# First mixture with a fixed region of rows per expert, written during the first attention

**Profiler page.** How to read it: one execution, slowest core, us unless ns; L and a number is a source line. 1 busy time by engine, 2 the same in 40 slices (tenths; PEclk the granted TensorE clock), 3 DMA queues, 4 the chain that set the end, 5 groups by cost and what they waited for, 6 DMA issues and landing times. The chain is left out here.

```text
span 1248.5 us, 23265 instructions
## 1 busy us (share of the span) xinstructions
PE 950.3 (76%) x6065; PEld 754.0 (60%) x6066; DVE 733.0 (59%) x2293; ACT 498.5 (40%) x1040; POOL 437.5 (35%) x528
## 2 busy tenths in 40 slices
PE   2948799998402999994872998888507999999883
PEld 2836577776301566663661776676406888888783
DVE  3556366664501667774965668887524666666555
ACT  1312344445101344441340555445204666666531
POOL 1030012111173244343223103344441666666643
PEclk9967899999656999997995899999756999999998
DMA  6987777883081111113776976673126676666155
GB/s 197 302 197 172 163 162 171 177 207 115 23 312 67 44 57 61 61 58 96 257 252 102 168 167 143 148 159 139 45 81 191 201 218 191 204 215 192 63 180 168
DMA packets 132464, 191.20 MB, mean 153 GB/s; under 512 B 15212, under 2 KB 110136, under 8 KB 129328
## 3 DMA queue, kind: packets, MB, share of 16 engines
q1 hardware_dynamic: 120080, 160.29, 48.5%
q0 software_dynamic: 10624, 27.80, 6.2%
q10 hardware_dynamic: 1696, 2.36, 0.6%
HBM read 109.98 MB, written 81.46 MB: 153 GB/s over the span
## 5 line engine op out<-in xcount | busy, mean ns | idle before, releaser
L1044 ACT ACTIVATE probs<-ps_p 128x512 f32<-128x512 f32 x256 | 150.6, 598 | 185.0 <-PE ps_p L760 180.5
L896 DVE TENSOR_REDUCE neg_max<-ps_s 128x2 f32<-128x512 f32 x256 | 171.3, 686 | 85.6 <-PE ps_s L732 83.8
L732 PE MATMUL ps_s<-k_stack,q_stack 65*128 65x256 f32 (+1 forms) x512 | 136.6, 366 | 27.2 <-DMA q_stack<-qd 21.1
L760 PE MATMUL ps_p<-q_stack,k_stack 128*128 128x256 f32 x512 | 126.5, 332 | 0.0
L732 PEld LDWEIGHTS ps_s<-k_stack,q_stack 65*128 65x128 f32 (+1 forms) x512 | 98.3, 214 | 38.6 <-issue 21.3
L2187 POOL DMA_INDIRECT expert_parts<-ye,sum_row x96 | 105.5, 1099 | 25.1 <-issue 25.1
L760 PEld LDWEIGHTS ps_p<-q_stack,k_stack 128*128 128x128 f32 x512 | 99.7, 195 | 10.9
L1262 POOL TENSOR_TENSOR m_rstd<-m_var,minus_half 128x2 f32<-128x2 f32 x16 | 11.4, 713 | 269.0 <-DVE m_var L1256 269.0
L1718 ACT ACTIVATE ht<-ps_m0ht,m_ln 128x128 f32<-128x128 f32 x160 | 60.1, 456 | 83.8 <-PE ps_m0ht L1689 83.8
L1681 PE MATMUL ps_m0h<-m_w,xgt 128*128 x160 | 81.3, 632 | 2.4 <-issue 1.0
L1697 PE MATMUL ps_m0y<-m_w,ht 128*128 x320 | 75.9, 380 | 0.6 <-DVE ys L1756 0.4
(11 more groups left out here) (276 smaller groups left out, 2492.4 us busy)
## 6 DMA issues: line engine op xcount, KB each, us to landing
m_w<-in_m_w SPq DMA_DIRECT2D x96, 256.0 KB, 3.7
k_stack<-kd SPq DMA_DIRECT2D x96, 128.0 KB, 4.2
q_stack<-qd SPq DMA_DIRECT2D x96, 128.0 KB, 5.7
slots_in<-zero_row SPq DMA_DIRECT2D x8, 1360.0 KB, 9.0
xe<-slots_in SPq DMA_DIRECT2D x32, 272.0 KB, 2.7
kd<-k_parts SPq DMA_DIRECT2D x32, 256.0 KB, 2.6
vd<-v_ones SPq DMA_DIRECT2D x16, 512.0 KB, 3.8
qd<-q_parts SPq DMA_DIRECT2D x32, 256.0 KB, 2.7
```

The source lines that it names most:

```text
L732: last = nc.tensor.matmul(bank[:, qt], QS[u][0:rows, n, qt * P:(qt + 1) * P], KS[u][0:rows, n], start=not masked, stop=not masked or qt == ...
L760: last = nc.tensor.matmul(bank[:, kt], KS[u][:, h, kt * P:(kt + 1) * P], QS[u][:, h], start=in_rows and not masked, stop=not masked and in ...
L896: nc.vector.tensor_reduce(NMAX[u][:, :, n], ps_s[n % 2][:], AX.X, ALU.max, negate=True).then_inc(reduced, 1)
L1044: nc.scalar.activation(PT[:, h % NP], ps_p[h % 2][:], ACT.Exp).then_inc(probs_done, 1)
```

**Timings so far.**

| what | value |
|---|---|
| median of 3 runs | 1240.12 us (1239.88 to 1245.35) |
| profiled execution, its own time | 1250.2 us |
| its span in the profile | 1248.5 us |
| PE busy | 950.3 us (76%) |
| DVE busy | 733.0 us (59%) |
| ACT busy | 498.5 us (40%) |
| POOL busy | 437.5 us (35%) |
| DMA moved | 191.20 MB, mean 153 GB/s |

**Reference program.**

```python
gates = jax.nn.softmax(xf @ gate_w, axis=-1)
topw, topi = jax.lax.top_k(gates, 2)
topw = topw / jnp.sum(topw, axis=-1, keepdims=True)
combine = jnp.sum(topw[:, :, None] * jax.nn.one_hot(topi, 8), axis=1)
h = jnp.einsum('td,edh->teh', xf, w1) + b1          # w1: 8 x 256 x 512
h = gelu(_ln(h, ln1_g, ln1_b))
y = jnp.einsum('teh,ehd->ted', h, w2) + b2          # w2: 8 x 512 x 256
out = _ln(jnp.einsum('ted,te->td', y, combine) + xf, ln_g, ln_b)
```

**Patch.** Each expert gets a fixed region of N = 2048 rows in `slots_in0`, so a row's place (expert x 2048 + place among the expert's rows) is known as soon as its batch is routed. The attention's GpSimd stream writes the rows of batch b-2 (4 indirect DMAs) at the end of its turn in batch b, and those of the last two batches after the attention. The zeros written during the attention now cover the whole of the larger first table; those of the second table are written in the expert stage, one part per tile. `w2`, `b1` and `b2` are loaded by the attention's SyncE stream over the key and query stacks that are no longer read. The placing stage keeps the turning of `ln1` and a VectorE chain that works out, for each of the 40 tiles, the expert, the first row in the table and how many rows are in use. The expert stage's loads read their row from that table.

```diff
 # prepare_mixtures
-    c["slots_in0"] = p.scratch("slots_in0", [TILES0 * P, D + EXT], fp32)
+    c["slots_in0"] = p.scratch("slots_in0", [E0 * N, D + EXT], fp32)
...
-        for l in (0, 1):
-            rows = c[f"slots_in{l}"].rearrange("(b p n) d -> b p n d", b=B, p=P)
-            sp.dma_start(rows[bass.ds(b, 1)].rearrange("o p n d -> p (o n) d"),
-                         c["zero_row"][:, 0:rows.shape[3]].unsqueeze(1).broadcast_to([P, rows.shape[2], rows.shape[3]]))\
-                .then_inc(c["filled"], 16)
+    rows = c["slots_in0"].rearrange("(e b p n) d -> b p e (n d)", b=B, p=P, n=2)
+    def fill(sp, b, u, R):
+        if not isinstance(b, int) or b >= 2:
+            sp.wait_ge(R.cleared[u], use_of(b, u) * 16)
+        sp.dma_start(rows[bass.ds(b, 1)].rearrange("o p e x -> p (o e) x"),
+                     c["zero_row"][:].unsqueeze(1).broadcast_to([P, E0, 2 * (D + EXT)])).then_inc(R.cleared[u], 16)
 # attention, GpSimd
-                if exists(b, -2) and l == 1:
+                if exists(b, -2):
                     R.scatter(pool, b - 2, u)
...
-                pool.wait_ge(R.xn_kept, B + 2)
+                R.scatter(pool, B - 1, (B - 1) % 2)
+                pool.wait_ge(R.xn_copied, B)
 # attention, SyncE, after the last batch
+                load_tables(sp, p, c, shifted)
+def load_tables(sp, p, c, shifted):
+    PARTS = 4
+    sp.wait_ge(shifted, (B - 1) * H)
+    for n in range(PARTS):
+        at = slice(n * E0 // PARTS, (n + 1) * E0 // PARTS)
+        sp.dma_start(c["w2"][:, at].rearrange("p e k d -> p (e k) d"),
+                     p.dram["m0_w2"][at].rearrange("e (k p) d -> p (e k) d", p=P)).then_inc(c["tables_loaded"], 16)
+    sp.wait_ge(shifted, B * H)
+    for n, w in (("b1", H0), ("b2", D)):
+        sp.dma_start(c["m0_" + n][:].rearrange("p e w -> p (e w)"), across_partitions(p.dram["m0_" + n], E0 * w))\
+            .then_inc(c["tables_loaded"], 16)
+    sp.wait_ge(c["tables_loaded"], (PARTS + 2) * 16)
 # Routing.place, first layer
-                nc.vector.tensor_reduce(self.POS[:, :, at], self.picked[:], AX.X, ALU.add)
-                for k in range(K):
-                    ins = nc.vector.tensor_copy(self.HOT[:, k, at], self.hot[:, k])
+            then(nc.vector.tensor_reduce(self.pos[:], self.picked[:], AX.X, ALU.add))
+            then(nc.vector.scalar_tensor_tensor(self.slotf[:], self.idxf[:], float(N), self.pos[:], ALU.mult, ALU.add))
...
+            ext = self.xn[u][:, :, D:D + 1 + 2 * K]
+            nc.vector.tensor_copy(ext[:, :, 0:1], self.c["token"][:, at].unsqueeze(2))
+                nc.vector.tensor_copy(ext[:, :, 1:2], self.idxf[:, 1].unsqueeze(2))
+            then(nc.vector.tensor_copy(self.slot[u][:], self.slotf[:]))
 # place_first: the loads of w2, b1, b2 and the 32 indirect DMAs are gone; VectorE:
+            together(nc.vector.tensor_scalar(cnt_i[:], c["carry"][:], float(P - 1), None, ALU.add),
+                     nc.vector.tensor_scalar(region[:], count[:, 0:E], float(N), None, ALU.mult))
+            together(nc.vector.tensor_scalar(cnt_i[:], cnt_i[:], 7, None, ALU.arith_shift_right))
+            together(nc.vector.tensor_copy(ends[0][:], cnt_i[:]))
+            for n in range(3):
+                far = 1 << n
+                together(nc.vector.tensor_copy(ends[n + 1][:, 0:far], ends[n][:, 0:far]),
+                         nc.vector.tensor_tensor(ends[n + 1][:, far:], ends[n][:, far:], ends[n][:, :E - far], ALU.add))
+            together(nc.vector.tensor_tensor(starts[:], ends[3][:], ends[0][:], ALU.subtract),
+                     nc.vector.tensor_tensor(past[:], per_tile(count[:]), per_expert(ends[3][:]), ALU.is_ge))
+            together(nc.vector.tensor_reduce(TEF[:], past[:], AX.X, ALU.add),
+                     nc.vector.scalar_tensor_tensor(limit[:], starts[:], float(P), c["carry"][:], ALU.mult, ALU.add),
+                     nc.vector.scalar_tensor_tensor(offset[:], starts[:], float(-P), region[:], ALU.mult, ALU.add))
+            together(nc.vector.tensor_tensor(mine[:], per_tile(TEF[:]), per_expert(count[:, 0:E]), ALU.is_equal),
+                     nc.vector.tensor_scalar(TE[:], TEF[:], float(E - 1), None, ALU.min))
+            together(nc.vector.tensor_tensor(offsets[:], mine[:], per_expert(offset[:]), ALU.mult),
+                     nc.vector.tensor_tensor(limits[:], mine[:], per_expert(limit[:]), ALU.mult))
+            together(nc.vector.tensor_reduce(tile_offset[:], offsets[:], AX.X, ALU.add),
+                     nc.vector.tensor_reduce(tile_limit[:], limits[:], AX.X, ALU.add))
+            together(nc.vector.scalar_tensor_tensor(ROW[:], count[:], float(P), tile_offset[:], ALU.mult, ALU.add),
+                     nc.vector.tensor_tensor(UNUSED[:], c["tile_row"][:], tile_limit[:], ALU.is_ge))
+            together(nc.vector.tensor_scalar(UNUSED[:], UNUSED[:], float(EMPTY), -1.0, ALU.mult, ALU.add))
 # experts_first, SyncE
-                sp.dma_start(xg[u][:], c["slots_in0"][bass.ds(j * P, P), :]).then_inc(x_loaded[u], 16)
-            in_steps(sp, TILES0, [(0, load)], NB)
+                row = sp.value_load(ROW[0:1, bass.ds(j, 1)], min_val=0, max_val=E0 * N - P)
+                sp.dma_start(xg[u][:], c["slots_in0"][bass.ds(row, P), :]).then_inc(x_loaded[u], 16)
+            def clear(j, u):
+                sp.dma_start(cleared[bass.ds(j, 1)].rearrange("o p x -> p (o x)"), c["zero_row"][:]).then_inc(slots_cleared, 16)
+            in_steps(sp, TILES0, [(0, load), (0, clear)], NB)
```

More of the change, by code:

```diff
@@ L153, in load_constants @@
     c["minus_half"] = p.sb("minus_half", [P, NT], fp32)
-    c["zero_row"] = p.sb("zero_row", [P, D + EXT], fp32)
+    c["zero_row"] = p.sb("zero_row", [P, 2 * (D + EXT)], fp32)
     c["stats"] = p.sb("x_stats", [P, NT, 6], fp32)
@@ L535, in attention @@
     start = p.top
-    KS = [p.sb(f"k_stack{l}{u}", [P, H, S], fp32r) for u in (0, 1)]
-    QS = [p.sb(f"q_stack{l}{u}", [P, H, S], fp32r) for u in (0, 1)]
+    KS, QS = zip(*[[p.sb(f"{n}_stack{l}{u}", [P, H, S], fp32r) for n in "kq"] for u in (0, 1)])
     V = [p.sb(f"v{l}{u}", [P, TB, H, HV], fp32) for u in (0, 1)]
@@ L552, in attention @@
     p.top = start
+    if fill:
+        tables_over_stacks(p, c)
+        p.top = start
     psum = ExitStack()
@@ L699, in batch @@
                 if fill:
-                    fill(sp, b)
+                    fill(sp, b, u, R)
                 if F:
@@ L712, in _ @@
             if fill:
-                sp.wait_ge(c["filled"], B * c["FILLS"] * 16)
+                load_tables(sp, p, c, shifted)
+                sp.wait_ge(c["filled"], B * 16)
         @block.tensor
@@ L1098, in routing_constants @@
     c["count"] = p.sb("count", [P, TILES0], fp32)
+    c["tile_row_i"] = p.sb("tile_row_i", [P, TILES0], int32)
+    c["tile_row"] = p.sb("tile_row", [P, TILES0], fp32)
     c["token_i"] = p.sb("token_i", [P, NT + SPARES * NS], int32)
@@ L1111, in _ @@
             nc.gpsimd.iota(c["token_i"][:, NT:], pattern=[[CAP, SPARES], [P, NS]], base=K1 * N + 1, channel_multiplier=1).then_inc(made, 1)
+            nc.gpsimd.iota(c["tile_row_i"][:], pattern=[[P, TILES0]], base=0, channel_multiplier=1).then_inc(made, 1)
             nc.gpsimd.memset(c["ones"][:], 1.0).then_inc(made, 1)
             nc.gpsimd.memset(c["before"][:], 1.0).then_inc(made, 1)
-            pool.wait_ge(made, 5)
+            pool.wait_ge(made, 6)
             nc.gpsimd.affine_select(out=c["before"][:], in_=c["before"][:], compare_op=ALU.is_gt, fill=0.0, base=0,
@@ L1119, in _ @@
         def _(dve):
-            dve.wait_ge(made, 6)
+            dve.wait_ge(made, 7)
             nc.vector.tensor_copy(c["count"][:], c["count_i"][:]).then_inc(made, 1)
+            nc.vector.tensor_copy(c["tile_row"][:], c["tile_row_i"][:]).then_inc(made, 1)
             nc.vector.tensor_copy(c["token"][:], c["token_i"][:, 0:NT]).then_inc(made, 1)
             nc.vector.tensor_copy(c["spare"][:].rearrange("p u s -> p (u s)"), c["token_i"][:, NT:]).then_inc(made, 1)
-            dve.wait_ge(made, 7)
+            dve.wait_ge(made, 8)
             nc.vector.tensor_scalar(c["choice_row"][:], c["count"][:, 0:K1].unsqueeze(1).broadcast_to([P, NS, K1]), float(N), None,
                                     ALU.mult).then_inc(made, 1)
-            dve.wait_ge(made, 10)
+            dve.wait_ge(made, 12)
 def routing_results(p, c, l, E, K):
     if l == 0:
-        c["xn"] = p.sb("xn_all", [P, NT, D + EXT], fp32)
-        c["hot"] = p.sb("choice_expert", [P, K, NT, E], fp32)
-        c["pos"] = p.sb("choice_place", [P, K, NT], fp32)
+        c["xn"] = p.sb("xn_all", [P, NT, D], fp32)
     else:
@@ L1153, in __init__ @@
         if l == 0:
-            self.HOT, self.POS = c["hot"], c["pos"]
             self.shift = p.sb("m0_ln_bb", [P, D], fp32)
@@ L1166, in __init__ @@
         self.hold_pool = p.sb(f"m_hold_pool{l}", [1, 2], fp32)
-        self.xn = [p.sb(f"m_xn{l}{u}", [P, TB, D + (EXT if l == 1 else 0)], fp32) for u in (0, 1)]
```

(127 more changed lines are left out.)

**Estimate beforehand.** GpSimd's 32 serial indirect DMAs were taken to bound the placing gap, where every engine waits. Saving 33 us there, with 0 to 2 us expected in the expert stage, gave 1207 us, range 1199 to 1217 us (8 in 10).

**Effect.** Run time went down by 0.7%.

| | before | after |
|---|---|---|
| median | 1244.57 us (16 runs, 1236.19 to 1253.46) | 1235.22 us (16 runs, 1229.48 to 1243.21) |
| profiled execution, its own time | 1250.2 us | 1236.7 us |
| its span | 1248.5 us | 1234.9 us |

The ratio is 0.993, with a 95% interval of 0.9908 to 0.9952: the change is worth some 9 us, where 33 were forecast. The gap around the placing stage shrank nearly as forecast. This is the changed kernel's timeline from the last rows written to the first expert tile, with the columns of the earlier trace rows.

The account below looks back on a forecast made before the run.

Parts of the forecast that it names:

- The gap: Between last routing step and first expert product: first product near 360 us instead of 393.0, 33 us saved.
- The first attention takes the writes: In the attention: TensorE sets the pace, busy 33.0 of 35 us; GpSimd, busy 3.9 us, gains some 5.1 us per batch.
- The slow case: In the attention: writes and zeros hold up loads by 6 us per batch (48 us), kernel about 1255 us; slower: chance 0.02.
- loads run four tiles ahead, so I expect 0 to 2 us: Expert stage: with loads four tiles ahead and DMA at 18%, the change was to cost 0 to 2 us.
- The zeros in the expert stage: Expert stage: the second table's zeros, 11.1 MB, add about 55 GB/s to DMA's 57 GB/s; 0 to 2 us expected.
- That the stages behind would run as before: Stages after the expert tiles, second attention included: no change in time was put down for them.

**Why the prediction was wrong.**

The forecast was 1207 us, 33 us less than before; measured were 1235.22 us against 1244.57 us. The main cause: of the 31.4 us that the shorter placing stage did save, 9.2 us were given back by the expert stage and 8.3 us by the second attention. That leaves 13.5 us between the two profiled executions, with 0.4 us more lost elsewhere on balance; the medians are 9.35 us apart because the profiled execution of before lay 5.6 us above its median, that of after 1.5 us above its own.

- **The gap** was right in its mechanism and nearly in size. TensorE was expected to start on expert tiles at 360 us and did so at 361.7 us, against 393.0 us before. From the last score of the first attention to that start the time fell from 102.8 to 70.8 us. The small miss lies in the last writes: they began at 342.3 us, not near 340 us, and from the last issue (347.1 us) to the chain of VectorE operations behind them (351.9 us) it took 4.8 us, where some 3 us were put for landing.
- **The first attention takes the writes** was right. GpSimd's busy time rose from 3.93 to 8.16 us in the 35 us from 205 us, with TensorE still busy 32.2 us; the scores lasted 202.6 us against 202.1 us. The slow case that the prediction named, a hold-up of the attention's loads by 6 us a batch, did not come.
- **"loads run four tiles ahead, so I expect 0 to 2 us"**, said of the expert stage, is the first step that failed: the stage took 9.2 us more. There are four buffers, but a load waits for the target row (the row numbers to which a tile's results are sent) of the tile four places earlier, and that step runs late, so a tile is turned only about 2.9 us after its load is issued. Turn, up product, statistics, target row, issue and landing close a loop over two tiles, with little slack against TensorE, which was busy 175.9 of 200 us there before. What the change added to that loop was 0.64 us for the row read behind the waits (0.18 to 0.82 us from target row to issue) and 0.15 us for the target row (0.41 to 0.56 us). With 0.79 us more in a loop of two tiles, the mean of some 22 tiles in mid-stage went from 4.30 to 4.55 us each, 0.5 us for two tiles; the rest of the 0.79 us is taken to have been slack. With the row read put ahead of the waits the stage fell from 177.1 to 173.3 us; with the target row made from a constant as well it fell to 169.3 us, against 168.0 us before.
- **The zeros in the expert stage** were expected to cost at most 2 us, and that was right: with them taken out of the stage it still took 178.6 us. Put back into the first attention they made its scores 9.4 us longer and the kernel 1248.35 us. So moving them paid, with no price that can be seen in the stage.
- **That the stages behind would run as before** is the second step that failed: the prediction put them at nothing without giving a reason. The second attention's program does the same work, but 25 VectorE instructions more stand ahead of its loop. At the loop's one return VectorE stopped for 6.86 us, and the scores took 187.7 us instead of 179.4. The stop lasted 6.4 to 6.9 us in the changed kernel and in each of the three edits of it that left that loop within 4 instructions of its place. With 231 writes to unused cells ahead, which put the loop 256 instructions past its old place, the stop was gone and the scores took 178.9 us; the kernel, which started on its tiles 7.5 us later for these writes, took 1233.63 us against 1235.22 us. A later start alone does not do it: with the zeros back in the first attention the loop returned 13.6 us later than in the changed kernel, and the stop was there. So the place of the loop causes it, not chance and not the change's memory traffic.

What VectorE waits for in that stop is inferred. While it stands still, the DMA record shows one load on an instruction queue from 765 to 768 us and one from 768 to 770 us, among loads of keys and queries that take all the DMA engines' time in the first of these stretches. The same holds for the other three executions with the stop: two such loads begin within each. In the kernel before and in the one with the 231 writes, none begins in the 7 us behind the same return (785.3 and 775.4 us). DMA queues (packets, MB, share of 16 engines), changed kernel from 765 to 771.9 us:

```profile
q1 hardware_dynamic: 112, 0.39, 48.4%
q0 software_dynamic: 191, 0.56, 27.9%
q14 instruction: 2, 0.02, 1.4%
```

Kernel before, from 785 to 792 us:

```profile
q1 hardware_dynamic: 288, 1.06, 77.3%
q0 software_dynamic: 99, 0.29, 17.3%
```

The record does not name the engine that such a load is for. The Trainium skill, Runtime: NRT & Kernel Launch, section "Instruction fetch mechanics", says that instructions are kept in blocks of 256, two at a time, and that a taken branch to one outside them has to fetch it first. By that rule a loop of 280 VectorE instructions, as this one is by its records, runs on without a fetch from some starting places and not from others, and 256 instructions further on it lies in its blocks as it did before; the run with the 231 writes agrees, but no record here shows the blocks themselves.

What stays open: 2.1 us lost between the stages, which is less than what single executions differ by there (114.7 to 121.7 us in the five executions with the change); and why the first attention took 4 to 5 us less in the two executions with the row read put ahead of the waits. How much of these two kernels' medians (1226.97 us, and 1223.11 us with the constant as well) is due to their edits is therefore not shown beyond the 3.8 and 4.0 us in the expert stage.

**What to carry to other kernels.**

Before counting buffers as lookahead, follow what releases a load, and time the whole loop from one release to the next: anything put behind that wait, here a register read that moved the issue by 0.64 us, stretches every round once the slack is used up. A value that depends on nothing waited for belongs ahead of the wait. When the instruction count ahead of a long loop changes, look for a single new stop at the loop's return, and compare a padded copy before blaming the data traffic.

**What the runs showed of the hardware that was not expected.**

- A read of a table entry into a register takes 0.27 us by its own record, but moved the issue of the DMA behind it by 0.64 us (0.18 to 0.82 us): SyncE runs more register steps between the two, the longest of them 0.15 us. The Trainium skill, DMA: Bandwidth & Descriptors, section "Latency and other measured facts", gives about 600 ns as the floor of `tensor_load`; the record of the read alone lies under that, and only the whole shift comes near it.
- 11.1 MB of zeros written beside the expert tiles cost nothing that can be seen (2.3 us median landing of a load with them and without), but 9.4 us in the first attention, where DMA was busy 65 to 90% of the time in the kernel before (35 us stretches from 135 to 275 us).
- 25 more VectorE instructions far ahead of a loop that was not touched cost 8 us in it (187.7 against 179.4 us).
